# Attention scores and row scores in one ring of five PSUM banks

## The diff under test

One ring of five banks, in the order in which TensorE fills it: tile, row scores, tile, row scores, and in slots without a tile row scores alone. Each product waits until the bank five places back is emptied, by VectorE if it held row scores, by ScalarE if it held a tile. The row scores of the first 12 slots, made when no tile is scored yet, keep the three banks. The rule for the last tiles, and the wait for all row maxima with it, goes.

```diff
-LAST_SCORES = 2 * (UNIT0[OWN - 2] + 8 * 2 - AHEAD)
+ROW_SCORES, TILE_SCORES = range(2)
+RING = M_RING + 2
+ROWS_BANK = [(2 + m % M_RING, ROW_SCORES, m - M_RING + 1) for m in range(2 * AHEAD)]
+SCORES_BANK = []
+def take_banks():
+    took = [(ROW_SCORES, 0)] * 2 + [(ROW_SCORES, len(ROWS_BANK) - M_RING + 1 + i) for i in range(M_RING)]
+    def take(kind, banks):
+        banks.append((len(took) % RING, *took[-RING]))
+        took.append((kind, len(banks)))
+    for s in range(8 * OWN):
+        for half in range(2):
+            for _ in scored_at(s)[:1]:
+                take(TILE_SCORES, SCORES_BANK)
+            if live((s + AHEAD) // 8):
+                take(ROW_SCORES, ROWS_BANK)
+        for _ in scored_at(s)[1:]:
+            take(TILE_SCORES, SCORES_BANK)
+            take(TILE_SCORES, SCORES_BANK)
+take_banks()
...
-        def score_bank(m):
-            if m < LAST_SCORES:
-                return ps_t[m % 2], m - 1
-            return (ps_m + ps_t)[(m - LAST_SCORES) % (M_RING + 2)], m - M_RING - 1 if m >= LAST_SCORES + M_RING else 0
+        def bank_of(taken):
+            return (ps_t + ps_m)[taken[0]]
...
+            def emptied(taken):
+                _, kind, count = taken
+                at_least(pe, (s_mr, s_e)[kind], count)
...
-                at_least(pe, s_mr, m - M_RING + 1)
+                emptied(ROWS_BANK[m])
...
-                bank, emptied = score_bank(2 * n + half)
-                at_least(pe, s_e, emptied)
-                if 2 * n + half == LAST_SCORES:
-                    pe.wait_ge(s_mr, 2 * UNITS * OWN)
+                bank = bank_of(SCORES_BANK[2 * n + half])
+                emptied(SCORES_BANK[2 * n + half])
```

More of the change, by code:

```diff
@@ L246, in scored_at @@
     return [(p, r)] if r <= last else []
+ROW_SCORES, TILE_SCORES = range(2)
[17 more added lines that the diff above has]
+take_banks()
+assert len(ROWS_BANK) == 2 * UNITS * OWN and len(SCORES_BANK) == 2 * UNIT0[OWN]
 def query_at(s, after):
@@ L714, in _ @@
                         nc.scalar.activation(probs[:, n % P_RING, 512 * half:512 * half + 512],
-                                             score_bank(2 * n + half)[0][:, :], ACT.Exp, scale=SCALE).then_inc(s_e, 1)
+                                             bank_of(SCORES_BANK[2 * n + half])[:, :], ACT.Exp, scale=SCALE).then_inc(s_e, 1)
                 if r == MAX_AT and live(i + 1):
@@ L804, in row_maxima @@
                 dve.wait_ge(s_ms, m + 1)
-                vec.tensor_reduce(row_max[:, p % 2, w, half:half + 1], ps_m[m % M_RING][:, 0:n * L],
+                vec.tensor_reduce(row_max[:, p % 2, w, half:half + 1], bank_of(ROWS_BANK[m])[:, 0:n * L],
                                   AX.X, ALU.max).then_inc(s_mr, 1)
@@ L1005, in row_scores @@
                     pe.wait_ge(s_norm, 2)
-                at_least(pe, s_mr, m - M_RING + 1)
+                emptied(ROWS_BANK[m])
                 for k, j in enumerate(KEYS[p][2 * half:2 * half + 2]):
-                    last = mm(ps_m[m % M_RING][:, L * k:L * k + L],
+                    last = mm(bank_of(ROWS_BANK[m])[:, L * k:L * k + L],
                               qstack[0:PARTS, p % Q_RING, h, 128 * qt:128 * qt + 128],
```

## The program it belongs to

```python
def _L0_conv_ref(x, w_in, b_in, w_out, b_out):   # T = 26 images on a sphere, H = 4 heads, dh = 32, L = 256
    idx, msk = _neighbors()                      # each image attends to its 3 or 4 neighbours
    ...
    scores = jnp.einsum('btqhd,btkhd->bthqk', qh, kh) / math.sqrt(dh)
    scores = scores + key_bias[None, :, None, None, :]
    attn = jax.nn.softmax(scores, axis=-1)
    out = jnp.einsum('bthqk,btkhd->btqhd', attn, vh).reshape(B, T, L, c)
    out = out @ w_out.T + b_out
    ...
x = x + _L0_conv_ref(_gn(x), ...)                # _gn: group norm; x is (104, 128, 16, 16)
# layer 1: four sweeps over rows and columns, each line + relu(conv1d of the line before it, 9 taps)
x = x + _L1_conv_ref(_gn(x), ...)
```

## Baseline

| what | us |
|---|---|
| median of 3 runs | 392.71 (392.62 to 392.92) |
| the profiled execution | 392.68, span of its slowest core 390.9 |
| TensorE busy (matmuls) | 374.9, 96% |
| VectorE busy | 311.9, 80% |
| ScalarE busy | 153.7, 39% |
| row maxima (L805), 208 of them | 122.9, mean 637 ns |
| exponentials (L714), 177 of 512 columns in the first two banks | 96.7, mean 598 ns |

### Profiler output for the unedited kernel

The page is one execution under the profiler, slowest core; times in us unless marked ns, Lnnn a source line. Parts: engine busy times, 40 slices in busy tenths (PEclk is TensorE's granted clock), DMA queues, the critical chain, the costliest instruction groups (busy, mean ns, idle before and its releaser), DMA issues.

```text
span 390.9 us, 13020 instructions; the slowest of 8 cores (389.5 to 390.9 us)
## 1 busy us (share of the span) xinstructions
PE 374.9 (96%) x5480; PEld 308.2 (79%) x5480; DVE 311.9 (80%) x869; ACT 153.7 (39%) x325; POOL 185.3 (47%) x165
## 2 busy tenths in 40 slices
PE   7996999999999999999999998999999989999997
PEld 3565977777777777778676645999999989999996
DVE  3899978889988887987989987777777767777775
ACT  1793376666666675566455766300000000000000
POOL 8400086995999999699595000122211101114442
PEclk9999699999999999999999999999999999999999
DMA  7459738543413303312100004000000000000111
GB/s 175 162 144 228 196 96 255 108 127 101 132 40 104 107 17 96 110 44 69 41 3 2 3 2 158 27 4 2 4 4 3 2 4 3 3 3 8 56 53 69
DMA packets 14341, 27.04 MB, mean 69 GB/s; under 512 B 1690, under 2 KB 10090, under 8 KB 14154
## 3 DMA queue, kind: packets, MB, share of 16 engines
q1 hardware_dynamic: 14246, 26.19, 23.9%
q10 hardware_dynamic: 36, 0.02, 0.0%
HBM read 16.78 MB, written 9.31 MB: 67 GB/s over the span
## 4 chain that ended last, share of the span: by engine, by line
PE 80%; DVE 13%; issue 2%; ACT 2%; DMA 1%; SPq 1%; DVEq 0%
PE ps_t L1232 14%; PE ps_t L1022 12%; PE ps_m L1232 12%; PE ps_o L1232 11%; PE ps_m L1008 11%; PE ps_o L1154 10%; DVE row_max L805 4%; PE ps_o L1049 3%; PE ps_k L1085 2%; DVE sums L520 2%; DMA cst<-small_dram 1%; DVE stats L799 1%; PE ps_o L1170 1%; DVE recip L885 1%; PE ps_k L1186 1%
## 5 line engine op out<-in xcount | busy, mean ns | idle before, releaser
L805 DVE TENSOR_REDUCE row_max<-ps_m 128x1 f32<-128x512 f32 x208 | 122.9, 637 | 19.5 <-PE ps_m L1008 18.6
L714 ACT ACTIVATE probs<-ps_t 128x512 f32<-128x512 f32 x177 | 96.7, 598 | 57.1 <-PE ps_t L1022 55.8
L520 POOL TENSOR_TENSOR sums<-sums,probs 128x1024 f32<-128x1024 f32 x36 | 85.6, 2378 | 5.2
L1008 PE MATMUL ps_m<-kstack,qstack 96*128 96x256 f32 x384 | 81.9, 296 | 0.7 <-DVE row_max L805 0.5
L1022 PE MATMUL ps_t<-qstack,kstack 98*128 98x256 f32 x354 | 81.2, 313 | 0.1
L520 POOL TENSOR_TENSOR sums<-probs 128x1024 f32<-128x1024 f32 x22 | 52.3, 2379 | 52.1 <-ACT probs L714 52.0
L617 POOL COPY state<-before 128x104 f32<-128x104 f32 x44 | 12.1, 274 | 121.6 <-DVE before L972 121.6
L1022 PEld LDWEIGHTS ps_t<-qstack,kstack 98*128 98x128 f32 x354 | 55.4, 190 | 16.9 <-issue 11.6
L1008 PEld LDWEIGHTS ps_m<-kstack,qstack 96*128 96x128 f32 x384 | 61.5, 195 | 4.0 <-DVE row_max L805 3.3
L1154 PE MATMUL ps_o<-probs,v 128*32 128x256 f32 x768 | 51.8, 385 | 0.1
L1232 PE MATMUL ps_o<-before,w_pairs 128*64 128x91 f32 x960 | 47.7, 241 | 0.0
(11 more groups left out here) (141 smaller groups left out, 459.0 us busy)
## 6 DMA issues: line engine op xcount, KB each, us to landing
parts_of_k_and_q<-parts SPq DMA_DIRECT2D x29, 256.0 KB, 3.0
kstack<-parts_of_k_and_q SPq DMA_DIRECT2D x17, 256.0 KB, 3.6
qstack<-parts_of_k_and_q SPq DMA_DIRECT2D x12, 256.0 KB, 3.6
kstack<-parts_of_k_and_q SPq DMA_DIRECT2D x17, 128.0 KB, 3.6
x_all<-x_dram SPq DMA_DIRECT2D x4, 512.0 KB, 8.7
w_later<-sweep_dram SPq DMA_DIRECT2D x1, 1728.0 KB, 8.2
qstack<-parts_of_k_and_q SPq DMA_DIRECT2D x12, 128.0 KB, 3.3
out_dram<-out_cols SPq DMA_DIRECT2D x3, 416.0 KB, 2.4
```

Source lines behind the costliest of these rows:

```text
L520: engine.tensor_tensor(sums[:, place, :], first, probs[:, tile % P_RING, :], ALU.add).then_inc(s_add[adder], 1)
L714: nc.scalar.activation(probs[:, n % P_RING, 512 * half:512 * half + 512], score_bank(2 * n + half)[0][:, :], ACT.Exp, scale=SCALE).then_in ...
L805: vec.tensor_reduce(row_max[:, p % 2, w, half:half + 1], ps_m[m % M_RING][:, 0:n * L], AX.X, ALU.max).then_inc(s_mr, 1)
L1008: last = mm(ps_m[m % M_RING][:, L * k:L * k + L], qstack[0:PARTS, p % Q_RING, h, 128 * qt:128 * qt + 128], kstack[0:PARTS, PLACE[j], h, :] ...
```

## Timing with the edit

Run time stayed within half a per cent, down by 0.43%.

The changed kernel takes 391.18 us (median of 7 runs, 390.62 to 391.59) against 392.71 us; the ratio is 0.9957, 95% interval 0.9947 to 0.9968, so 1.7 us less by the ratio. The ratios in this text leave out the executions in which some cores ran at a granted clock of 0.81 to 0.96 and the kernel took 6 to 10% longer, so they can differ by up to 0.0006 from the ratio of the medians given.

A forecast was written before the change was run, and what follows sets the result against it. TensorE was taken to set the pace between 45 and 207.5 us, its weight loads waiting little. Sum: 392.7 - 0.8 (row scores alone) + 0.5 (both kinds) - 0.9 (end) = 391.5 us, between 390.0 and 393.0 us.

The forecast's parts named there:

- Row scores alone: Slots holding only row scores: five banks instead of three let TensorE run on during VectorE's reciprocals, a gain of 0.8 us.
- the fixed gap: Start-up gap of up to 0.41 us in TensorE's weight loads, about one per pair of slots, which the ring can't remove.
- Slots with both kinds: Where tiles and row scores alternate: slack moves, and two or three stretches hit cost 0.5 us.
- The feared cost: Where both kinds alternate, a tile waits for a row maximum one product pair (0.24 us) earlier; 0.5 us counted.
- The gate at the end: Near the end, the first tile's 1.2 us wait for all row maxima goes, a gain of 0.9 us.
- the sweeps: The sweeps: nothing moves there.
- What was feared on the slow side: Four-neighbour images: tiles cost TensorE 0.24 us over three slots, ten images, 7 us; a third gives 393.7 us; slower: chance 0.13.

## Afterwards

### Why the prediction was right in its sum and wrong in two of its three terms

The forecast was 391.5 us, between 390.0 and 393.0, faster with a chance of 0.60; the kernel takes 391.18 us. Two of the three terms of its sum were wrong and nearly cancelled, so the closeness of the sum is luck. The main cause is that TensorE lost short waits for PSUM banks between slots 0 and 91 (a slot is an eighth of the work for a query image), in two places: by the traces 1.1 us in the slots with row scores alone and a net 0.8 us in the slots with both kinds. Sharing the banks only around the first kind gave a ratio to the kernel before of 0.9979 (0.9965 to 0.9992), sharing them only between gave 0.9987 (0.9978 to 0.9995), the whole change 0.9957 (0.9947 to 0.9968).

**Row scores alone: right, and a little small.** The forecast counted 0.8 us, because with five banks instead of three TensorE could run on while VectorE made up its reciprocals. The trace gives 1.14 us, of which 0.81 in slot 78, where TensorE had waited 0.74 us for a row maximum held up by a reciprocal of 0.95 us (187.22), and 0.34 in slot 62, where it had waited 0.28. With the banks shared only in and right after these slots, the gains there were 0.80 and 0.34 us. The forecast took three of the seven waits put down to the row maxima, 2.8 us in all, for the fixed gap described below; four of them are that gap, 1.65 us, two are the waits of slots 62 and 78, and one of 0.16 us lies in a slot with both kinds.

**Slots with both kinds: wrong in sign.** The forecast took all ten of TensorE's waits put down to ScalarE for a fixed gap that no bank explains, and, with nothing to gain there, booked a loss of 0.5 us because a tile now waits for a maximum one product pair sooner. The gap is real: where a product with weights of 128 columns follows value products or row sums, 0.41 us of idle time stand between the weight loads in every kernel, whatever semaphore is named. Seven of the ten are that gap, at 0.41 us each. The other three, of 0.17 to 0.18 us (slots 1, 82 and 86), have neither value products nor row sums ahead of them, and neither have two waits of 0.24 us among the 32 put down to "issue" (slots 4 and 84). After the change the first half of the tile waits in none of these five slots. The kernel before, slot 82 and its neighbour (timeline, ScalarE and weight loads):

```profile
193.79 2.28 ACT L714 ACTIVATE probs<-ps_t 128x512 f32<-128x512 f32 x4 [0.62 <-PE ps_t L1022]
...
194.44 0.30 PEld L1022 LDWEIGHTS ps_t<-qstack,kstack 98*128 98x128 f32 x2 [0.17 <-ACT probs L714]
```

Row scores lie ahead of this load, not a value product. Its bank was being read by the first of four exponentials, 599 ns each: 193.79 + 0.60 = 194.39, and the load starts at 194.44. With two banks a tile half waits for the half just two before it; in the common ring the row scores, made later, wait for that half instead, and the tile waits for a maximum three row products old. The first halves of the tiles gained 3.2 us in sum (3.0 in even slots), much of it in pieces of 0.07 to 0.19 us, too short to show among the waits that were listed. The feared cost exists too, 2.0 us in the second halves: 0.75 in slot 86, 0.44 in slot 1, 0.33 in slot 82, under 0.2 in each of the rest. Slot 86 of after:

```profile
199.91 0.63 DVE L829 TENSOR_REDUCE row_max<-ps_t 128x1 f32<-128x512 f32 x1
...
200.59 0.30 PEld L1049 LDWEIGHTS ps_t<-qstack,kstack 98*128 98x128 f32 x2 [0.70 <-DVE row_max L829]
```

VectorE was late there after a reciprocal of 0.95 us (199.04), and the tile waited for the maximum that ended at 200.54. Together with the smaller pieces the slots with both kinds come to -0.8 us, not +0.5. So the step that failed is the reading of these waits: a gain of 3.2 us was put at nothing, and the cost of 2.0 us at 0.5.

**The gate at the end: wrong.** Before, the first tile in a row-score bank (slot 92) had to wait for all row maxima, 1.2 us in the trace; the forecast gave 0.9 us for the end of this wait. The wait went, and nothing came of it: slot 92 got 1.11 us shorter and slot 94 1.23 us longer. VectorE's own queue sets the time there. Before, on VectorE and the weight loads:

```profile
213.77 0.24 DVE L869 TENSOR_REDUCE max_parts<-row_max 128x8 fp32r<-128x16 f32 x2
213.79 0.53 PEld L1022 LDWEIGHTS ps_m<-qstack,kstack 98*128 98x128 f32 x4 [1.17 <-DVE row_max L805]
...
216.74 1.16 DVE L520 TENSOR_TENSOR sums<-sums,probs 128x1024 f32<-128x1024 f32 x1
...
217.95 0.20 PEld L1049 LDWEIGHTS ps_o<-sums,ones 128*32 128x32 f32 x8 [0.23 <-DVE sums L520]
```

The same stretch after the change:

```profile
212.19 0.25 DVE L893 TENSOR_REDUCE max_parts<-row_max 128x8 fp32r<-128x16 f32 x2
...
215.16 1.16 DVE L544 TENSOR_TENSOR sums<-sums,probs 128x1024 f32<-128x1024 f32 x1
...
216.38 0.16 PEld L1076 LDWEIGHTS ps_o<-sums,ones 128*32 128x32 f32 x8 [1.50 <-DVE sums L544]
```

From the reduction of the maxima to the end of the last sum shown VectorE needs 217.90 - 213.77 = 4.13 us before and 216.32 - 212.19 = 4.13 us after, with a reciprocal, a sum and a second reciprocal back to back before that last sum, and no idle time. TensorE arrives at its row sums earlier and waits 1.50 us instead of 0.23. With the gate alone removed and the old banks elsewhere the ratio was 0.9994 (0.9983 to 1.0004), and with the gate kept in the changed kernel 0.9965 (0.9955 to 0.9976), which overlaps the whole change's; from slot 92 to the end of the slots that kernel took 21.34 to 21.35 us on the seven cores with a full granted clock, the changed kernel 21.34 to 21.36. That the sweeps do not move was right (149.4 and 149.3 us).

So a gain of 0.9 us that did not come and a loss of 0.5 us that turned into a gain of 0.8 nearly cancelled. What was feared on the slow side was a tile waiting 0.24 us for VectorE three times in each of ten images with four neighbours, 7 us in all. It cost 2.0 us, most of it in three slots, and there are nine such images. A third of the 7 us does not quite give the 393.7 us stated for it either: it is 393.4 with the feared 0.5 us replaced, 393.9 with both.

### What to carry to other kernels

When two readers empty banks at uneven times, one ring in the producer's order can help, here where one kind ran alone and where the ring of two was too short for its own reader. But a borrowed bank must come back in turn: opening the tile banks to row scores and closing the row banks to the next tiles made the kernel 0.3% slower. Before a removed wait is booked as a gain, follow the engine that was waited for to the next product that needs it; if that is the same engine's queue, the wait only moves. And where a wait's length repeats, 0.41 us here, look at what the engine did before it rather than at the releaser's name; then check each remaining wait of the group by its place. Before the slowest core of a profile is compared with another's, look at its granted clock in that stretch: with the gate kept it was 0.66 for 5 us on one core, which alone took 1.0 us longer from there to the end of the slots.

### What the runs showed of the hardware

When weights of 128 columns follow value products or row sums (weights of 128 x 32, one column group per head), their load starts 0.41 us after the last load of 32 columns ends. This is so 34 times between slots 0 and 91, on every core, in all eight kernels and behind either reader's semaphore. Where the two small products of the maxima (16 columns) lie between, the idle time before the 128 columns is 0.21 us, ten times of eleven. The other way round, from 128 to 32 columns, it is 0.13 us. The Trainium skill, TensorEngine Tiling (Array Packing), Tiling Modes, says that changing the tiling mode drains TensorE. The trace agrees in that idle time stands at each of these changes, though of unequal length by direction, and no run here separates the drain from anything else in the gap. The 34 gaps of 0.41 us are 14 us, more than all bank waits that the change removed.
